# Attention with a gate: values and row sums of two heads in the two halves of TensorE's columns, and x's first tiles loaded in pairs

## The edit

`PV` now issues four matmuls of 64 columns per block of keys: values of head 0 into partitions 0 to 63 and of head 1 into 64 to 127 of one bank, and, with a stationary matrix of ones, the sums into the same partitions of the second bank. Turning the sums, Ln and the product are then one instruction each over 128 partitions. The first four tiles of x come in two loads from an input laid out by the host, `xn` has two buffers for these four, 40 small matmuls run on TensorE before the first transpose, and `bv` and `bo` are read as 128 full rows. The scheduler orders the former prologue too, with estimated landing times, and takes GpSimd's early additions (`XB`) only after the estimated arrival of `bob`, and only when no mask of the next three units is open.

```diff
-QUOTA = [[23] * NPAIR, ...
+QUOTA = [[24] * NPAIR, ...
...
-    order += [("LNS", 0), ("LNR", 0), ("LNA", 0), ("LNS", 1), ("LNR", 1), ("LNS", 2), ("LNR", 2)]
-    for tt in range(4):
-        whole("T", tt)
...
-    whole("K", 0, 0)
-    whole("Q", 0, 0)
+    queue = [("T", tt) for tt in range(4)] + [("K", 0, 0), ("Q", 0, 0)] + [("V", tt, 0) for tt in range(3)]
+    cur, given, target = [None, 0], [0], [48.0]
...
                 if w == ("V", NTT - 1, 1):
                     order.append(("BO",))
+                    done["BO",] = clock[0] + 6.0
...
-        open_masks = m_next[0] < len(masked) and masked[m_next[0]] < 2 * s_next[0]
-        if residuals and there(("XF",)) and there(("G", 15, 1), 0.1) and not open_masks:
+        open_masks = m_next[0] < len(masked) and masked[m_next[0]] < 2 * s_next[0] + 3
+        if residuals and there(("XF",)) and there(("BO",)) and there(("G", 15, 1), 0.1) and not open_masks:
...
+    xn2 = [xn, at("xn_b", [NP, E], F16, o_PT + 4 * 2048)]
...
-            sp.dma_start(out=xfirst[0][:], in_=x_d[0:NP, :]).then_inc(s_xf[0], 16)
+            sp.dma_start(out=xfirst[:, 0:2, :].rearrange("p a b -> p (a b)"), in_=x0_d[0]).then_inc(s_xf[0], 16)
             sp.dma_start(out=eye[:], in_=eye_d).then_inc(s_eye, 16)
...
+            sp.dma_start(out=xfirst[:, 2:4, :].rearrange("p a b -> p (a b)"), in_=x0_d[1]).then_inc(s_xf[1], 16)
...
-                    sp.dma_start(out=bob[:], in_=bo_d.to_broadcast([NP, E])).then_inc(s_bo, 16)
+                    sp.dma_start(out=bob[:], in_=bo_d).then_inc(s_bo, 16)
...
             pe.wait_ge(s_eye, 16)
+            for i in range(WARM):
+                pe.matmul(PSS[:, i % 4, 0:NP], eye[:], eye[:], start=True, stop=True)
...
                         if sc == 0 and u > 0:
 
-                            pe.wait_ge(s_nrm, 2 * (8 * tc + p) - 1)
-                        pe.matmul(PSO[:, 0, off:512], Vp[:, sc, p, 0:128], PT[u % 6][:, 0, off:512],
-                                  start=first, stop=last)
-                        if sc == 0 and u > 0:
-
-                            pe.wait_ge(s_nrm, 2 * (8 * tc + p))
-                        pe.matmul(PSO[:, 1, off:512], Vp[:, sc, p, 64:192], PT[u % 6][:, 1, off:512],
-                                  start=first, stop=last).then_inc(s_pv, 1)
+                            pe.wait_ge(s_nrm, 8 * tc + p)
+
+                        ones = Vp[:, sc, p, 64:128]
+                        for bank, (l, r) in enumerate(((Vp[:, sc, p, 0:64], Vp[:, sc, p, 128:192]), (ones, ones))):
+                            pe.matmul(PSO[0:64, bank, off:512], l, PT[u % 6][:, 0, off:512], start=first, stop=last)
+                            ins = pe.matmul(PSO[64:128, bank, off:512], r, PT[u % 6][:, 1, off:512],
+                                            start=first, stop=last)
+                        ins.then_inc(s_pv, 1)
...
-                    dve.transpose(tS[0:64, :], PSO[64:128, 0, :])
-                    dve.transpose(tS[64:128, :], PSO[0:64, 1, :]).then_inc(s_turn, 1)
+                    dve.transpose(tS[:], PSO[:, 1, :]).then_inc(s_turn, 1)
...
-                    dve.tensor_tensor(QA[tc][0:64, p, :], PSO[0:64, 0, :], R[0:64, :],
-                                      ALU.mult).then_inc(s_nrm, 1)
-                    dve.tensor_tensor(QA[tc][64:128, p, :], PSO[64:128, 1, :], R[64:128, :],
-                                      ALU.mult).then_inc(s_nrm, 1)
+                    dve.tensor_tensor(QA[tc][:, p, :], PSO[:, 0, :], R[:], ALU.mult).then_inc(s_nrm, 1)
...
-                    act.activation(R[0:64, :], PSO[64:128, 0, :], AF.Ln)
-                    act.activation(R[64:128, :], PSO[0:64, 1, :], AF.Ln).then_inc(s_lnl, 1)
+                    act.activation(R[:], PSO[:, 1, :], AF.Ln).then_inc(s_lnl, 1)
```

## What the kernel has to compute

```python
x = hidden_states                                # (8, 2048, 1024), f16
xn = layernorm(x)
q, k, v = (xn @ w.T + b for w, b in (q, k, v))   # 16 heads of 64; q scaled by 64 ** -0.5
a = softmax(q @ k.T + causal_mask).astype(f16)   # per head, 2048 x 2048
s = (a @ v) @ wo.T + bo
g = silu(xn @ weight.T + pooled(xn) @ disha)     # pooled: sums over groups of 64 columns
out = x + s * g
```

## Where the time went without the edit

| | before |
|---|---|
| median of 3 runs | 558.04 us (557.6 to 575.7) |
| profiled execution | 557.45 us, span of its slowest core 555.9 us |
| TensorE busy | 517.8 us, 93% of the span |
| VectorE, ScalarE, GpSimd busy | 276.0, 356.1, 124.6 us |
| TensorE in 0 to 20 us | 8.53 us busy |
| values and sums (L723 and L728) | 640 matmuls, 111.3 and 109.0 us busy |
| scores (L705) | 640 matmuls, 100.0 us busy |
| sums turned (L836) | 24 of 719 ns, and 24 more in L837 |
| chain that ended last | TensorE 81%, DMA 3% (`bob` 2%, first x 1%) |
| load of `bob` | 9.6 us to landing |

### Its profile

The page is one execution under the profiler, slowest core; times in us unless marked ns, Lnnn a source line. Parts: engine busy times, 40 slices in busy tenths (PEclk is TensorE's granted clock), DMA queues, the critical chain, the costliest instruction groups (busy, mean ns, idle before and its releaser), DMA issues.

```text
span 555.9 us, 9610 instructions; the slowest of 8 cores (550.9 to 555.9 us)
## 1 busy us (share of the span) xinstructions
PE 517.8 (93%) x2688; PEld 210.4 (38%) x2688; DVE 276.0 (50%) x431; ACT 356.1 (64%) x423; POOL 124.6 (22%) x157
## 2 busy tenths in 40 slices
PE   2888999999999998999999999999996999999995
PEld 1334443433433443344433334333432333333342
DVE  4357476688460623553234443142402556765766
ACT  2266568575646838784877774765558487777730
POOL 0432333232110201110111111010103122441325
PEclk9999999999999999999999999999999899999999
DMA  7933355235120200111011121111224123233214
GB/s 168 282 123 114 96 148 138 58 116 131 59 76 2 75 21 1 57 39 39 1 38 38 41 77 38 39 39 38 77 84 87 54 79 96 71 100 114 76 58 153
DMA packets 17488, 43.68 MB, mean 79 GB/s; under 512 B 2336, under 2 KB 2336, under 8 KB 17056
## 3 DMA queue, kind: packets, MB, share of 16 engines
q1 hardware_dynamic: 17440, 43.07, 26.3%
HBM read 34.67 MB, written 8.39 MB: 77 GB/s over the span
## 4 chain that ended last, share of the span: by engine, by line
PE 81%; DVE 5%; issue 5%; ACT 3%; DMA 3%; POOL 1%; DVEq 0%; SPq 0%; ACTq 0%; POOLq 0%
PE PSF L693 45%; PE PSS L705 14%; PE PSO L723 11%; PE PSO L728 10%; ACT PT L891 2%; DMA bob<-bo 2%; DMA xfirst<-x 1%; PE PSF L659 1%; PE PSS L693 1%; DVE tS L837 1%; DVE tS L836 1%; DVE Vp L778 1%; DVE st L745 0%; POOL PT L921 0%; DVE QA L795 0%
## 5 line engine op out<-in xcount | busy, mean ns | idle before, releaser
L891 ACT ACTIVATE PT<-PSS,neg 128x1024 f16<-128x1024 f32 (+1 forms) x320 | 298.2, 983 | 112.1 <-PE PSS L705 111.4
L921 POOL TENSOR_TENSOR PT<-PT,tri_sb 128x256 f16<-128x256 f16 x128 | 90.5, 717 | 356.9 <-ACT PT L891 353.2
L693 PE MATMUL PSF<-XG,wqk 128*128 128x512 f16 x512 | 126.7, 379 | 2.0 <-DVE KT L789 0.8
L723 PE MATMUL PSO<-PT,Vp 128*128 128x512 f16 (+1 forms) x320 | 111.3, 351 | 5.7 <-POOL PT L921 4.5
L728 PE MATMUL PSO<-PT,Vp 128*128 128x512 f16 (+1 forms) x320 | 109.0, 349 | 0.5 <-DVE QA L855 0.3
L705 PE MATMUL PSS<-QA,KT 64*128 64x512 f16 (+3 forms) x640 | 100.0, 351 | 10.0 <-ACT PT L891 5.3
L693 PEld LDWEIGHTS PSF<-XG,wqk 128*128 128x128 f16 x512 | 46.1, 98 | 57.5 <-issue 12.0
L693 PE MATMUL PSF<-wv_sb,XG 128*128 128x512 f16 x256 | 64.9, 387 | 1.7 <-DVE Vp L778 1.3
L705 PEld LDWEIGHTS PSS<-QA,KT 64*128 64x128 f16 x640 | 30.0, 93 | 94.3 <-issue 91.0
L778 DVE TENSOR_TENSOR Vp<-PSF,bvb 128x512 f16<-128x512 f32 x32 | 22.0, 688 | 83.0 <-PE PSF L693 82.7
L693 PE MATMUL PSF<-wo_sb,QA 128*128 128x512 f16 x224 | 56.8, 382 | 1.9 <-DVE QA L855 1.4
(11 more groups left out here) (48 smaller groups left out, 286.9 us busy)
## 6 DMA issues: line engine op xcount, KB each, us to landing
wqk<-wqk SPq DMA_DIRECT2D x32, 512.0 KB, 3.9
xin<-x SPq DMA_DIRECT2D x24, 256.0 KB, 3.3
out<-esb SPq DMA_DIRECT2D x24, 256.0 KB, 2.1
wbuf<-wT SPq DMA_DIRECT2D x16, 256.0 KB, 3.9
wv_sb<-wv SPq DMA_DIRECT2D x2, 1024.0 KB, 12.4
wo_sb<-wo SPq DMA_DIRECT2D x1, 2048.0 KB, 10.2
out<-elast SPq DMA_DIRECT2D x8, 256.0 KB, 2.4
xfirst<-x SPq DMA_DIRECT2D x4, 256.0 KB, 5.4
```

Of the source, the lines that this page charges most:

```text
L693: ins = pe.matmul(ps(n), l, r, start=ec == 0, stop=ec == ECH - 1)
L723: pe.matmul(PSO[:, 0, off:512], Vp[:, sc, p, 0:128], PT[u % 6][:, 0, off:512], start=first, stop=last)
L891: act.activation(PT[u % 6][:, :, off:512], PSS[:, 2 * t[2]:2 * t[2] + 2, off:512], AF.Exp, bias=neg2[:], scale=0.125).then_inc(s_exp, 1)
L921: pool.tensor_tensor(a, a, tri2, ALU.mult).then_inc(s_mask, 1)
```

## A guess before measuring

TensorE, busy for 93% of the span, was taken as the bound: 558 - 7 (`bob`) - 5 (start) - 1.4 (end) + 2 (shapes) = 546.6, about 2 less for fewer waits on sums, so 545 us, range 534 to 568.

## Measured

Slower: a run takes 0.7% more time than it did.

The change made the kernel a little slower: its undisturbed runs took 561.26 and 561.71 us, 1.007 of the kernel before (95% interval 1.0041 to 1.0099). (In two more of its four runs some cores ran at a lower clock and took 580 and 581 us; such runs of either kernel are left out of every ratio here.)

The account below looks back on a forecast made before the run.

Parts of the forecast that it names:

- The halves run side by side: Values and sums on TensorE: two half-width matmuls run together and stream the same columns, as the scores' row halves do.
- 2 us for new shapes: TensorE's new half-width matmul shapes: a change of shape costs something, charged at 2 us in all.
- The way to slower: Every one of 160 value batches pays 0.2 to 0.3 us around half width, 32 to 48 us; near 585 us; slower 0.21.
- Fewer waits on the sums, about 2 us: TensorE's waits on the sums become fewer, taking about 2 us more off 546.6 us.
- halved VectorE and ScalarE work: Outside the three named places, this halved work is hidden, because TensorE waits little for it.
- 7 us from the stall on `bob`, out of 8.7: At 415 to 435 us, GpSimd's early additions go behind the arrival of `bob`, saving 7 of about 8.7 us.
- The 2.9 us: Second window of the `bob` stall: TensorE's granted clock falling to 0.71 costs about 2.9 us more.
- 5 us at the start: TensorE's start: two tiles per load, a second `xn` buffer and warming matmuls return 5 us.
- 1.4 us at the end: Last chain: one turn and one product of 0.7 us each leave it, saving 1.4 us.

## Looking back

### Why the prediction was wrong

The main cause: half width makes TensorE change the shape of its matmuls 494 times instead of 320, and every change costs about 0.097 us between starts. That is 17 us for the 174 new ones, with 3 us more inside the batches, against 2 us that the prediction charged. Fewer waits behind the values and the cured stall gave most of it back, and the result is 4 us over the kernel before (561.5 against 557.6 us, ratio 1.007) instead of 13 us under it, at the predicted 545 us.

- **The halves run side by side: right.** Their starts lie within 0.01 us in 584 of 640 pairs and 0.03 us apart at most, and pairs of 512 columns follow every 0.21 to 0.22 us.
- **2 us for new shapes: the step that failed.** The prediction had seen that four score matmuls took 0.28 us over two streams, called this the cost of a change of shape, and then neither took its price per border nor counted the new borders. The 0.28 us itself was misread: two of the four matmuls have 384 columns, so the excess is 0.34 us, of which about 0.11 us lies at the border behind them and 0.23 us between the two score streams, where the shape stays. The price was in the trace before: 0.1 us into and out of each score batch (300.15 to 300.46 us, where the columns take 0.21), while the borders between value batches and the 128x128 work cost 0.002 us. The count was in the order: 57 borders into value batches and 117 out of them lie against 128x128 work in the changed kernel. A run with 198 more changes of shape and the same matmuls took 21 us more; the same rearrangement at full width, where it adds no change of shape, cost 2.8 us. This isolates the change of shape from the doubled number of matmuls. With values and sums put back to full width, and the rest left changed, the kernel took 553.66 us, 0.995 of the kernel before. The Trainium skill, "TensorEngine Tiling (Array Packing)", section "Tiling Modes", says that changing the tiling mode drains TensorE; the trace agrees, in that each change shows a stop of about 0.1 us. What fills it stays open: the trace also shows that the next weight load, which takes 0.1 us, starts with the running matmul where the shape stays and only with its own matmul where it changes, and no run separates the two.
- **The way to slower was named, and oversized:** 0.2 to 0.3 us for each of 160 batches. Many value batches stand next to scores, where a change of shape was paid before, so it came to 174 changes of 0.1 us, about 0.11 us per batch.
- **Fewer waits on the sums, about 2 us: mis-sized the other way.** The prediction held the halved VectorE and ScalarE work to be hidden elsewhere. TensorE's gaps of over 0.16 us, outside the start and the lowered clock, fell from 34.3 to 19.5 us in sum. With half width kept and only the turns, products and first Ln made two instructions again, the kernel took 582.15 us, 1.0458: about 21 us in the same order list. Of that, 10.9 us are waits of a pair's first value matmul for the product that frees its bank. VectorE is busy for half of the span, but this product stands between two pairs on TensorE. Not all of the 21 us is a gain of the change. In that run a pair's first matmul waits for both products, in the kernel before for one; and an order list made for longer durations hides part: with its own list the full-width kernel had 14 us more of idle gaps than the changed kernel (33.2 against 19.5 us), and in the order list of the changed kernel it took 566.97 us, 13 us more than in its own.
- **7 us from the stall on `bob`, out of 8.7: right in kind, about 5 us.** GpSimd had waited for that row and done its early additions before the next mask, with TensorE behind it; the new order takes the additions later. In the changed kernel the 225th of the 320 exponentials starts 9.9 us later than before, the 257th 4.9 us later. In the run with full width put back the 225th exponential starts 1.7 us later than before the change (395.1 against 393.4 us) and the 257th 3.6 us earlier (449.9 against 453.5), a gain of 5.3 us across the stretch of the stall. The granted clock there is 1.00 instead of 0.71. The 2.9 us that the prediction took for the clock counted the whole window, in which TensorE stood idle for 4.1 us; the matmuls that ran there lost 2.2 us.
- **5 us at the start: not there.** The first scores started at 28.84 us instead of 28.41, and by 30 us TensorE had streamed 2.7 us less of its work, so the start cost some 3 us. The prediction had TensorE's waits for normalized tiles shrink by two tiles per load, a second buffer and warming matmuls. The transposes of the fourth tile did start earlier, at 17.66 us instead of 19.02, but the first key tile now falls into GpSimd's memset of 6.92 us, and a cast of 16 columns on VectorE, which its bias needs, took 3.78 us instead of 0.17, until the memset ended. TensorE waited 2.49 us, and the granted clock was 0.54 to 0.61 from 26 to 30 us. With the cast on ScalarE it took 0.21 us, the first scores started at 24.66 us, and the kernel took 557.45 us, 1.0007 instead of 1.007. The rest of the start brought less too: work on the first load, now of two tiles, began at 4.88 us instead of 3.94, the warming matmuls ran until 9.2 us although the first normalized tile was there at 8.41, and the first eight full matmuls still took 3.45 us (3.57 before), at a granted clock of 0.62 and 0.52 in the windows from 12 to 16 us. No run takes the paired loads, the second buffer and the warming matmuls apart.
- **1.4 us at the end: right in the chain,** one turn and one product of 0.7 us each less: from the last turn to the end it is 15.15 us instead of 16.56. TensorE's wait of 1.4 us for the last product is gone with them.

The sum as measured on the spans: 22 us of surcharges on TensorE, less 15 us of idle gaps, less 6 us of the stall's last wait and lowered clock, plus 3 us at the start, is 4 us more (555.9 to 559.7). What remains open is how much of the 14 us of waits saved against full width the shorter work brings by itself and how much the order list made for it. Nor did any run join full width with the cast on ScalarE; the full-width run still had that cast at 3.40 us.

### What to carry to other kernels

Before packing small matmuls beside others, count in the order of TensorE's work how many borders between shapes are new, and multiply by the price that the trace shows at a border that exists already; streams that cost nothing extra can still lose at their ends. An engine that is busy for half of the span can hold the bottleneck engine at each hand-over of a buffer, so a shorter step there is worth what the waits at that hand-over say, and a static order list has to be made for the durations that it will meet. When work is moved forward, look at what runs on the other engines in the new place.

### What the runs showed of the hardware

- A change of shape between 64-row, 64-column and 128x128 matmuls cost 0.09 to 0.11 us in the median of every common kind of border in the two kernels, in either direction; borders between value batches and the 128x128 work, when they had one shape, cost 0.002 to 0.003 us. In the changed kernel the weight load behind a change starts 0.30 to 0.31 us after the matmul of 512 columns before it in the median, where the shape stays with it.
- Two 64-column matmuls of 128 rows with different moving data, issued one behind the other, take the time of one: 0.21 to 0.22 us for 512 columns, 0.24 us for the first pair behind a change of shape.
- A cast on VectorE from and to SBUF stood for 3.78 us beside a memset on GpSimd and ended with it; the addition out of PSUM of 128x512 took its usual 0.69 us beside the same memset, and ScalarE's copy of the same 16 columns 0.21 us. The Trainium skill, "SBUF — State Buffer", section "Who interferes with whom", says that VectorE and GpSimd share a pair of ports as a lock held for the whole instruction, that casts are among the operations which can take it, and that ScalarE waits for nobody; the three durations agree with it.
